# Attention on one Trainium2 core: the row maxima's parts are transposed into spare columns of a bank that a 384-key piece half fills, ScalarE takes them later, and one unit gets one piece fewer

## What was changed

The turn loses its bank. Its 128 columns now go to columns 384 to 511 of the bank of piece 5, which has 384 keys, directly ahead of that piece's matmul. For that the pieces are ordered anew: pieces 4 to 7 are the 384-key pieces that were 12 to 15, and 512-key pieces stand in 8 to 15; pieces 16 to 37 are as before. The three banks now go round without a gap, over the groups too. ScalarE still takes the parts behind unit 12's exponential, and waits there for VectorE's reduction of piece 5. Unit 4 has one piece where it had two, and unit 7 has two where it had one.

```diff
-    for qt in reversed(range(KT)):
-        n = P * (qt + 1)
-        for k0 in range(0, n, QUAD):
-            fill(qt, k0, min(QUAD, n - k0))
+    late = [(qt, k0, min(QUAD, P * (qt + 1) - k0)) for qt in reversed(range(KT)) for k0 in range(0, P * (qt + 1), QUAD)]
+    early = [(KT - 1, 0, QUAD), (KT - 2, QUAD, QUAD - P)]
+    for piece in early + [p for p in late if p not in early]:
+        fill(*piece)
...
-BESIDE = [2, 2, 2, 2, 2, 2, 2, 1, 2, 1, 2, 2, 2, 2, 2, 2, 2, 2, 2, 2]
+BESIDE = [2, 2, 2, 2, 1, 2, 2, 2, 2, 1, 2, 2, 2, 2, 2, 2, 2, 2, 2, 2]
...
-TURN_SLOT = 3
-TURN_AT = SLOT_AT[TURN_SLOT]
+TURN_SLOT = 2
...
-def bank_of(e):
-
-    return (e if e < TURN_AT else e + 1) % BANKS
+def bank_of(G, e):
+
+    return (G * NPIECE + e) % BANKS
+
+
+def maxima_to(G, e):
+
+    return G * NOPS + OPS_TO[e + 1] if e >= 0 else (G - 1) * NOPS + OPS_TO[NPIECE + e + 1]
+
+
+TURN_AT = SLOT_AT[TURN_SLOT + 1] - 1
+TURN_COL = QUAD - P
...
-def turn_bank(pe, env, bank):
-
-    pe.matmul(bank[0:MROWS * GH * KT, 0:P], env["mparts"][:].rearrange("p r c -> p (r c)"), env["identb"][:],
+def turn_bank(pe, env, bank, at=0):
+
+    pe.matmul(bank[0:MROWS * GH * KT, at:at + P], env["mparts"][:].rearrange("p r c -> p (r c)"), env["identb"][:],
...
                 def piece(G, e):
 
-                    if e == TURN_AT + BANKS - 1:
+
+                    pe.wait_ge(piece_max, maxima_to(G, e - BANKS))
+                    if e == TURN_AT + BANKS:
                         pe.wait_ge(mT_ready, G)
-                    else:
-                        freed = e - BANKS if e < TURN_AT or e >= TURN_AT + BANKS else e - BANKS + 1
-                        pe.wait_ge(piece_max, G * NOPS + (OPS_TO[freed + 1] if freed >= 0
-                                                          else OPS_TO[NPIECE + 1 + freed] - NOPS))
-                    fill_bank(pe, env, MX[bank_of(e)], G, e)
-
-                def turn_maxima(G):
-
+                    if e == TURN_AT:
+                        turn_maxima(G - 1, MX[bank_of(G, e)])
+                    fill_bank(pe, env, MX[bank_of(G, e)], G, e)
+
+                def turn_maxima(G, bank):
                     pe.wait_ge(parts_ready, G + 1)
-                    if G + 1 < NGROUP:
-                        pe.wait_ge(piece_max, (G + 1) * NOPS + OPS_TO[TURN_AT - BANKS + 1])
-                    turn_bank(pe, env, MX[TURN_AT % BANKS])
+                    turn_bank(pe, env, bank, TURN_COL)
...
-                        if G + 1 < NGROUP and u == NUNIT - EARLY + TURN_SLOT - 1:
-                            take_maxima(act, env, MX[TURN_AT % BANKS], G + 1)
+                        if G + 2 < NGROUP and u == NUNIT - EARLY + TURN_SLOT:
+                            act.wait_ge(piece_max, maxima_to(G + 2, TURN_AT))
+                            take_maxima(act, env, MX[bank_of(G + 2, TURN_AT)], G + 1, TURN_COL)
+                        if G + 2 == NGROUP and u == NUNIT - EARLY + TURN_SLOT + 1:
+                            take_maxima(act, env, MX[0], G + 1, TURN_COL)
```

More of the change, by code:

```diff
@@ L108 @@
 EARLY = 10
-BESIDE = [2, 2, 2, 2, 2, 2, 2, 1, 2, 1, 2, 2, 2, 2, 2, 2, 2, 2, 2, 2]
+BESIDE = [2, 2, 2, 2, 1, 2, 2, 2, 2, 1, 2, 2, 2, 2, 2, 2, 2, 2, 2, 2]
 assert len(BESIDE) == NUNIT and sum(BESIDE) == NPIECE
 SLOT_AT = [sum(BESIDE[(NUNIT - EARLY + i) % NUNIT] for i in range(n)) for n in range(NUNIT + 1)]
-TURN_SLOT = 3
-TURN_AT = SLOT_AT[TURN_SLOT]
+TURN_SLOT = 2
 BANKS = 3
-assert (NPIECE + 1) % BANKS == 0
 FIRST_LIST = [(0, e) for e in range(NPIECE)] + [(1, e) for e in range(SLOT_AT[EARLY])]
@@ L127, in first_pieces @@
     return FIRST_LIST[at + of * slot // 8:at + of * (slot + 1) // 8]
-def bank_of(e):
-    return (e if e < TURN_AT else e + 1) % BANKS
+def bank_of(G, e):
[4 more added lines that the diff above has]
+TURN_COL = QUAD - P
+assert all(at + w <= TURN_COL for _, _, _, w, at in PIECES[TURN_AT])
 def build(nc, x, w_qkT, w_veT, b_qk, b_v, b_ent, ln_g, ln_b, w_outT, b_out, w_gate, w_up, w_down, out):
@@ L344, in fill_bank, with take_maxima @@
     mm.then_inc(env["piece_ps"], 1)
-def turn_bank(pe, env, bank):
-    pe.matmul(bank[0:MROWS * GH * KT, 0:P], env["mparts"][:].rearrange("p r c -> p (r c)"), env["identb"][:],
+def turn_bank(pe, env, bank, at=0):
+    pe.matmul(bank[0:MROWS * GH * KT, at:at + P], env["mparts"][:].rearrange("p r c -> p (r c)"), env["identb"][:],
               start=True, stop=True).then_inc(env["mT_ps"], 1)
-def take_maxima(act, env, bank, G):
+def take_maxima(act, env, bank, G, at=0):
     act.wait_ge(env["mT_ps"], G + 1)
@@ L358, in take_maxima @@
         act.wait_ge(env["m_in"][(G - 1) % NG], ((G - 1) // NG + 1) * 16 * MROWS)
-    act.activation(env["mT"][:], bank[0:MROWS * GH * KT, 0:P], ACT.Copy).then_inc(env["mT_ready"], 1)
+    act.activation(env["mT"][:], bank[0:MROWS * GH * KT, at:at + P], ACT.Copy).then_inc(env["mT_ready"], 1)
 def reduce_bank(dve, env, bank, G, e):
@@ L369, in reduce_bank @@
         mask = future[:, 2 * QUAD - w:] if k0 + w == P * (qt + 1) else future[:, 0:w]
-        dve.tensor_tensor_reduce(out=env["masked"][:, bank_of(e), at:at + w], in0=bank[:, at:at + w],
+        dve.tensor_tensor_reduce(out=env["masked"][:, bank_of(G, e), at:at + w], in0=bank[:, at:at + w],
                                  in1=mask, scale=-1.0, scalar=-MASKED, op0=ALU.add, op1=ALU.min,
@@ L1109, in _ @@
                             piece(to, e)
-                        if G + 1 < NGROUP and u == NUNIT - EARLY + TURN_SLOT - 1:
-                            turn_maxima(G + 1)
+                        if G + 2 == NGROUP and u == NUNIT - EARLY + TURN_SLOT:
+                            pe.wait_ge(piece_max, NGROUP * NOPS)
+                            turn_maxima(G + 1, MX[0])
                         for k in turns(G, u):
@@ L1279, in _ @@
                         for e in es:
-                            reduce_bank(dve, env, MX[bank_of(e)], to, e)
+                            reduce_bank(dve, env, MX[bank_of(to, e)], to, e)
                             if e == 0 and G + 1 < NGROUP:
```

## The program it belongs to

```python
scores = jnp.einsum('bhqd,bhkd->bhqk', q, k) * scale
scores = jnp.where(causal[None, None], scores, -jnp.inf)
probs = jax.nn.softmax(scores / TEMP, axis=-1)     # TEMP = 0.1
...
out = jnp.einsum('bhqk,bhkd->bhqd', probs, v)
```

## Baseline

| profile of the kernel before | |
|---|---|
| time of the profiled execution | 1753.49 us |
| its span | 1751.7 us |
| TensorE matmul busy | 1681.1 us (96%) |
| VectorE busy | 1500.3 us (86%) |
| ScalarE busy | 983.7 us (56%) |
| GpSimd busy | 578.5 us (33%) |
| VectorE's reductions of pieces (line 370), busy | 733.4 us, 1468 instructions |
| VectorE idle just before them | 111.9 us, of which 103.6 us ended by TensorE's piece (line 342) |
| TensorE's pieces (line 342), idle before the matmuls | 16.5 us and 2.6 us |
| granted TensorE clock | 0.993 |

### Its profile

One profiled execution on the slowest core, in us unless ns is written; L12 is line 12 of the kernel. 1 busy time (PEld: TensorE's weight loads), 2 busy tenths in 40 slices (PEclk: granted clock), 3 DMA queues, 4 the chain that ended last, 5 costly groups with the idle time before them and its releaser, 6 DMA issues. The chain is left out here.

```text
span 1751.7 us, 31224 instructions
## 1 busy us (share of the span) xinstructions
PE 1681.1 (96%) x10436; PEld 953.3 (54%) x10436; DVE 1500.3 (86%) x4739; ACT 983.7 (56%) x1348; POOL 578.5 (33%) x673
## 2 busy tenths in 40 slices
PE   7999989999999999999999999969999999999997
PEld 4555543444444444444444444447777777777775
DVE  7788678889888898888888988569999999999986
ACT  3545466666666666666666666633444444444433
POOL 6866621011011020110101100336555554555542
PEclk9999999999999999999999999999999999999999
DMA  6987646364446464563646451110001000010001
GB/s 194 275 229 211 193 93 97 54 109 70 96 79 96 74 102 81 83 100 65 104 69 104 74 99 41 53 55 13 25 25 47 25 24 24 24 48 24 12 13 36
DMA packets 141807, 141.82 MB, mean 81 GB/s; under 512 B 52710, under 2 KB 106086, under 8 KB 141670
## 3 DMA queue, kind: packets, MB, share of 16 engines
q1 hardware_dynamic: 141676, 140.17, 38.1%
HBM read 87.89 MB, written 42.99 MB: 75 GB/s over the span
## 5 line engine op out<-in xcount | busy, mean ns | idle before, releaser
L370 DVE CUSTOM_DVE_ANT_0 masked<-mx,future 128x512 bf16<-128x512 f32 (+3 forms) x1468 | 733.4, 552 | 111.9 <-PE mx L342 103.6
L1141 ACT ACTIVATE pt<-st 128x1024 f32<-128x1024 f32 (+2 forms) x640 | 578.2, 938 | 268.3 <-PE st L1052 155.9
L1503 PE MATMUL psum<-hold,xqT 128*128 128x352 f32 x1024 | 316.0, 461 | 5.1 <-ACT sg L1576 3.0
L342 PE MATMUL mx<-hold 96*128 96x512 bf16 (+3 forms) x1084 | 285.9, 329 | 16.5 <-DVE mneg L370 10.0
L1068 PE MATMUL oo<-pt,vg 128*32 128x512 f32 (+3 forms) x3072 | 300.7, 494 | 0.2 <-ACT pt L1141 0.2
L1049 PE MATMUL st<-hold 99*128 99x512 bf16 (+3 forms) x1152 | 296.8, 327 | 0.1
L1503 PEld LDWEIGHTS psum<-hold,xqT 128*128 128x128 f32 x1024 | 190.1, 191 | 103.6 <-ACT sg L1576 4.7
L342 PEld LDWEIGHTS mx<-hold 96*128 96x128 bf16 x1084 | 94.1, 97 | 217.1 <-DVE mneg L370 144.4
L1052 PE MATMUL st<-identb,future 128*128 128x128 bf16 x1024 | 195.7, 220 | 0.0
L391 POOL CAST mparts<-mneg 128x32 bf16<-128x32 f32 x32 | 6.7, 209 | 548.2 <-DVE mneg L379 536.2
L1521 PE MATMUL psum<-hold,hT 128*128 128x256 f32 x768 | 176.1, 379 | 0.0
(11 more groups left out here) (133 smaller groups left out, 2119.2 us busy)
## 6 DMA issues: line engine op xcount, KB each, us to landing
hold<-qk_parts SPq DMA_DIRECT2D x288, 128.0 KB, 6.3
qk_parts<-parts SPq DMA_DIRECT2D x128, 192.0 KB, 3.1
attn<-in_x SPq DMA_DIRECT2D x16, 512.0 KB, 5.5
v_gated<-vp SPq DMA_DIRECT2D x16, 512.0 KB, 4.5
vraw<-v_gated SPq DMA_DIRECT2D x32, 256.0 KB, 5.8
attn<-oT SPq DMA_DIRECT2D x256, 32.0 KB
rs<-inverse_sums SPq DMA_DIRECT2D x32, 256.0 KB
hold<-in_x SPq DMA_DIRECT2D x16, 512.0 KB, 4.3
```

The source lines that it names most:

```text
L342: mm = pe.matmul(bank[:, at:at + w], env["qp"][g][0:ROWS, j, qt * P:(qt + 1) * P], env["kp"][g][0:ROWS, j, k0:k0 + w], start=True, stop=True)
L370: dve.tensor_tensor_reduce(out=env["masked"][:, bank_of(e), at:at + w], in0=bank[:, at:at + w], in1=mask, scale=-1.0, scalar=-MASKED, op0= ...
L1141: act.activation(pt[:, s % RING, heads[0]:heads[-1] + 1, 0:w], unit(u), ACT.Exp, scale=EXP_SCALE).then_inc(exp_done, 1)
L1503: mm = pe.matmul(psum[:, bank + part, 0:HALF], xqT[:, k, t * P:(t + 1) * P], w[:, k, part * HALF:(part + 1) * HALF], start=(k == 0), stop= ...
```

## Measured

Change in run time: -0.7%.

The changed kernel takes 1745.68 us, the median of 7 runs (1740.68 to 1750.53), against 1756.69 us before (7 runs, 1754.79 to 1762.06): ratio 0.993, 95% interval 0.9911 to 0.9949. That is 11.0 us faster.

A forecast was written before the change was run, and what follows sets the result against it. No engine was taken as full: TensorE sets the pace in program order and stops at banks VectorE has not emptied. 0.25 + 0.3 - 0.15 = 0.4 us per group, times 29, about 11 us, gave 1750 us (1739 to 1762).

The forecast's parts named there:

- the forecast's sum: Over the attention's groups: 0.25 + 0.3 - 0.15 = 0.4 us per group, times 29, about 11 us gained.
- The stop at unit 5: Units 4 and 5: TensorE's second piece starts 0.55 us after the first, some 0.33 us waiting for VectorE; 0.3 us gained.
- The stop at the turn: At the turn, which holds one bank, piece 6 waits for piece 4; about 0.25 us per group taken as gained.
- The price of the order: Units 16 and 17: four pieces grow to 512 keys, 0.5 us more on VectorE, 0.15 us of it new stops.
- The strongest way to the other side: VectorE full in units 14 to 19: both gains waited away, 15 us added, about 1775 us; slower given 0.14.
- 0.4 us times 29: The net gain per attention group, taken over roughly 29 groups: about 11 us.

## Looking back

### Why the prediction was right

It forecast 1750 us, 1739 to 1762, and faster; measured were 1745.68 us and 11.0 us gained, where the forecast's sum was 11 us. The mechanism was the one named: TensorE stopped, in program order, at pieces (matmuls whose row maxima VectorE takes) whose bank VectorE had not emptied, and two such stops went. That 11 met 11.0 is in part luck: the forecast counted from 1760.56 us, where the 7 runs before have 1756.69 us, and its errors partly cancel (below). The main cause of the gain is the pieces beside units 4 and 7: with that change alone the kernel took 1747.43 us against 1757.37 us (ratio 0.9924), 9.9 us less, and the rest of the change without it took 1752.27 us (0.9967), 5.1 us less. In the medians the two do not add up to the whole: with the whole change the kernel took 1745.68 us, and the step from 1747.43 us is within the scatter of the runs. What order and turn add to the pieces is read from the traces alone, 27.75 to 27.62 us in an ordinary group.

What the traces show of an ordinary group, by stretches, from the starts of each unit's first score matmul (us, one trace of each kernel; the rest of a group, 9.85 us, is alike in all):

| kernel | units 4-7 | units 11-13 | units 15-19 | group |
|---|---|---|---|---|
| before | 6.30 | 5.12 | 6.81 | 28.09 |
| pieces beside units 4 and 7 alone | 5.96 | 5.12 | 6.81 | 27.75 |
| new order alone | 6.30 | 4.83 | 7.16 | 28.14 |
| new order and turn in spare columns | 6.30 | 4.65 | 7.16 | 27.96 |
| whole change | 5.96 | 4.65 | 7.16 | 27.62 |

- The stop at unit 5, put at 0.3 us, was 0.34 us. The kernel before started two pieces 0.55 us apart where one takes about 0.21 us to issue, because VectorE had not emptied the bank. One piece less there removes the wait. The piece that unit 7 gets instead, ahead of a stretch in which VectorE idled, adds 0.16 us there, no more than the issue of the 384-column piece that it is. Units 4 to 7 are 0.34 us shorter with this alone, and no other stretch changes.
- The stop at the turn (the 128-column matmul that transposes the maxima's parts), put at 0.25 us, was 0.26 us: 0.08 us go with the order alone, with narrower pieces, which VectorE reduces sooner (0.56 against 0.69 us), and 0.18 us with the turn's move into the last quarter of piece 5's bank (384 of its 512 columns are the piece's), since the pieces then have all three banks. A further 0.21 us in units 11 to 13 are columns that moved, and come back in units 16 and 17.
- The price of the order (384-column pieces early, where the turn finds spare columns, and wide ones late, in units 16 and 17), put at 0.15 us of new stops, was 0.14 us: 0.35 us in units 15 to 19, less 0.21 us for the wider pieces. With the order alone the kernel took 1760.08 us against 1757.37 us (ratio 1.0014, 1.0002 to 1.0026).
- The strongest way to the other side, both gains waited away between units 14 and 19, did not come in ordinary groups: the stretches add up to the hundredth, each change in its own units. So 0.4 us forecast per ordinary group is 0.47 us measured.
- What the forecast did not see: "0.4 us times 29" took all groups for alike. The seven with weights won 0.78 us each, mostly since the stops around the turn were longer there (units 11 to 13 went from 6.54 to 5.82 us, where ordinary groups went from 5.12 to 4.65), and the seven with the inversion of the softmax sums lost 0.47 us on average. In the changed kernel's trace VectorE stood 5.0 us in all for the sums (0.5 us before). The two errors cancel only in part: 14 x 0.47 + 7 x 0.78 - 7 x 0.47 is about 8.7 us in the 28 groups of the traces, where 28 x 0.4 would be 11.2, and the loss by the waits is 7 us. The step from these 8.7 us to the 11.0 us between the medians is not shown by the pair of traces, whose executions lie only 5.2 us apart. With the inversion two units later there was no wait and the kernel took 1742.23 us (1739.75 to 1744.71), which by the times alone is not clear of the changed kernel's 1745.68 us (1740.68 to 1750.53).

How much of that wait belongs to the change stays open. From the issue of the load of the sums VectorE needed 5.75 us on average to come to the inversion in the kernel before and 5.03 us in the changed one, so the margin fell by 0.7 us. But the landing, too, took 2.5 to 5.9 us in the one trace and 3.6 to 7.5 us in the other, and with the pieces beside units 4 and 7 alone there were 3.0 us of waits as well. There is one trace of each kernel, and the landing differs much between executions: with the inversion two units later, which is the changed program but for where the inversion stands, the sums landed 4.3 us after the issue on average, and in the changed kernel 5.5 us. Had they landed in the changed kernel as they did there, VectorE would have waited about 1 us in all and not 5.0 (an estimate, group by group, from the landings of the one trace and the arrivals of the other).

Matmul busy time says nothing of all this: it is 96% of the span in both kernels. The Trainium skill, Perfetto Trace Analysis, "Identifying the Most-Contended Engine", says that this share is no good measure of how close a kernel is to the roofline, since pipelined matmuls look smaller in the trace. The traces agree that it is no good measure, with 1681.1 and 1681.7 us busy in spans of 1751.7 and 1746.5 us; the reason that the page gives is not what they show. The same page, "Optimization Strategy", says that a gap that comes back all along, on the engine that should be saturated, can mean that there is too little SBUF or PSUM for the next tile. The traces agree: the stop at the turn came in every group, and what the order had left of it went when the turn no longer held a bank of its own.

### What to carry to other kernels

Where two engines hand banks to each other and neither is full, look for the places at which the leading engine meets two hand-overs in a row with little work between, and move one of them to where the other engine idles: that was worth 0.34 us a group here, and the trace before showed both places. Put wide pieces where the leading engine has much else to do and narrow ones where it has little; here the order that freed the bank for the pieces made new stops of 0.14 us a group, against 0.26 us of stop at the turn that went. After even a small shift, look for loads that an engine meets in program order: here the margin ahead of one fell by 0.7 us, and in the trace the waits for it rose from 0.5 to 5.0 us, though how much of that the shift made stays open.

### What the runs showed of the hardware

The 64 KB load of the sums took 1.9 to 7.5 us from issue to landing in the 42 cases of these six traces. In all 42 it landed 0.8 to 1.8 us after the last of the twelve 128 KB loads of queries and keys that SyncE had issued in the 9 to 10.5 us ahead of it, with five small stores between them and it. Its landing time followed the loads ahead of it. The Trainium skill, DMA: Bandwidth & Descriptors, "Queues, rings and completion order", says that on each DMA engine descriptors of such a queue are consumed in ring order, but that a later one may finish its write before an earlier one. The traces agree with the first, as no load of the sums landed before the twelve issued ahead; whether a later one can finish first is not shown here.

The same 0.95 us reciprocal on VectorE cost 0.28 us of a group's time behind unit 15 and 0.74 us behind unit 17, where TensorE has fewer score columns left with which to hide it; that this is the reason was not tried by itself.
